# Delta-rule and attention stages without hardware loops, a key head's loads in four parts, and some decay factors ahead of their scans

**Profile.** One profiled execution on the slowest core, in us unless ns is written; L12 is line 12 of the kernel. 1 busy time (PEld: TensorE's weight loads), 2 busy tenths in 40 slices (PEclk: granted clock), 3 DMA queues, 4 the chain that ended last, 5 costly groups with the idle time before them and its releaser, 6 DMA issues. The chain is left out here.

```text
span 4952.8 us, 145582 instructions
## 1 busy us (share of the span) xinstructions
PE 4182.5 (84%) x62052; PEld 2732.9 (55%) x62052; DVE 3232.5 (65%) x6011; ACT 2130.0 (43%) x3774; POOL 1507.2 (30%) x1609
## 2 busy tenths in 40 slices
PE   7626886677767887997999999999999999779999
PEld 6515654323324664444676767676766767545555
DVE  6797644688887777744677777777777777531111
ACT  3446443644444554323554555555555555321111
POOL 1001100188893220000343433333433333212222
PEclk9869887888899998998999999999999999789999
DMA  0000000133341001001000000000000000031111
GB/s 32 18 26 10 0 12 19 46 116 114 123 141 45 1 1 33 20 0 39 18 20 21 20 21 20 21 20 21 21 23 21 20 20 4 8 115 49 53 54 45
DMA packets 70627, 174.60 MB, mean 35 GB/s; under 512 B 14322, under 2 KB 27636, under 8 KB 67444
## 3 DMA queue, kind: packets, MB, share of 16 engines
q1 hardware_dynamic: 70036, 165.96, 10.6%
HBM read 163.04 MB, written 2.88 MB: 34 GB/s over the span
## 5 line engine op out<-in xcount | busy, mean ns | idle before, releaser
L2416 POOL TENSOR_TENSOR dn_eb<-dn_ee,dn_cc 128x512 f32<-128x512 f32 x64 | 66.7, 1042 | 1119.6 <-DVE dn_cc L2530 1119.6
L2956 DVE TENSOR_TENSOR moe_hh<-moe_si,moe_pu 128x512 f32<-128x512 f32 x104 | 71.5, 688 | 450.5 <-PE moe_pu L2845 444.2
L1667 POOL TENSOR_TENSOR ssm_ub<-ssm_dtu,ssm_bcn 128x512 f32<-128x512 f32 x256 | 319.6, 1269 | 31.9 <-DVE ssm_ph L1726 29.1
L2123 PE MATMUL dn_bA<-core_XT,dn_w 128*128 128x512 f32 x512 | 274.3, 661 | 59.6 <-issue 41.3
L2460 DVE SCALAR_TENSOR_TENSOR core_XN<-dn_bA,dn_w,core_XN 128x504 f32<-128x504 f32 (+2 forms) x384 | 280.8, 731 | 44.0 <-ACT core_XN L2297 24.0
L1628 ACT ACTIVATE ssm_da<-core_XN,ssm_al 128x504 f32<-128x504 f32 x256 | 173.9, 683 | 253.5 <-DVE ssm_ph L1726 156.6
L1565 PE MATMUL ssm_py<-ssm_hc,core_ident 128*128 128x512 f32 x352 | 201.7, 675 | 74.6 <-DVE ssm_hc L1730 44.4
L2908 POOL TENSOR_TENSOR moe_hw<-moe_hh,moe_cb 128x512 f32<-128x512 f32 x100 | 126.7, 1267 | 451.5 <-DVE moe_hh L2956 392.3
L2889 ACT ACTIVATE moe_si<-moe_pg 128x512 f32<-128x512 f32 x104 | 62.1, 597 | 466.1 <-PE moe_pg L2845 466.1
L1726 DVE TENSOR_TENSOR_SCAN ssm_ph<-ssm_da,ssm_ub 128x512 f32<-128x512 f32 x176 | 214.7, 1220 | 47.6 <-ACT ssm_da L1628 25.5
L2255 PE MATMUL dn_po<-dn_wo,dn_cT 128*128 128x256 f32 x1024 | 240.8, 389 | 1.1 <-ACT dn_cT L2357 1.1
(11 more groups left out here) (515 smaller groups left out, 10511.3 us busy)
## 6 DMA issues: line engine op xcount, KB each, us to landing
ssm_bcn<-ssm_bct SPq DMA_DIRECT2D x128, 512.0 KB, 3.6
dn_cb<-dn_cum SPq DMA_DIRECT2D x32, 512.0 KB, 8.0
dn_w<-in_dn_w SPq DMA_DIRECT2D x16, 776.0 KB, 4.9
moe_cb<-moe_rows SPq DMA_DIRECT2D x64, 192.0 KB, 2.8
moe_w<-in_moe_w SPq DMA_DIRECT2D x26, 384.0 KB, 9.9
moe_cb<-moe_rows SPq DMA_DIRECT2D x64, 128.0 KB, 3.0
dn_wo<-in_dn_w SPq DMA_DIRECT2D x16, 256.0 KB, 3.7
moe_cb<-moe_rows SPq DMA_DIRECT2D x64, 64.0 KB, 2.6
```

The lines of the kernel that those rows point to most:

```text
L1667: pool.tensor_tensor(ub[u % NUB][:, :], dtu[q % 2][:, c, :], bcn[i % NB][:, 0, :], ALU.mult).then_inc(ub_ready, 1)
L2123: mm = pe.matmul(bank[:, :], wp[:, kc, gi * P:(gi + 1) * P], g.XT[:, kc, q * CH:(q + 1) * CH], start=kc == 0, stop=kc == DC - 1)
```

**Old kernel.**

- median of 3 runs: 4951.31 us (4946.84 to 4957.85)
- profiled execution: 4954.54 us, span 4952.8 us
- TensorE matmul busy: 4182.5 us, 84%
- VectorE busy: 3232.5 us, 65%
- ScalarE busy: 2130.0 us, 43%
- GpSimd busy: 1507.2 us, 30%
- mean granted TensorE clock: 0.926 of full speed
- instruction queues of the DMA: 464 packets, 7.60 MB and 127 packets, 1.04 MB

**Computes.**

```python
x = x + l0_attn(ln(x)); x = x + l0_xattn(...); x = x + l0_ffn(...)
x = x + l1_attn(ln(x)); x = x + l1_xattn(...); x = x + l1_ffn(...)
x = x + l2_attn(ln(x)); x = x + l2_xattn(ln(x), mask, ctx); x = x + l2_ffn(...)
x = x + l3_attn(ln(x)); x = x + l3_xattn(...); x = x + l3_ffn(...)

# the softmax attentions, per head
w = softmax(q @ k.T * scale + mask);  y = w @ v

# l2_attn: 512 channels, 16 states each, a scan over the tokens
dA = exp(A * dt);  dBu = dt * B * hs
h = dA_t * h + dBu_t;  y = sum_n(h * C_t)
y = (y + hs * D) * silu(gate)

# l3_attn: 16 key heads with two value heads each, keys and values of 128
state = state * exp(g_t)
delta = (v_t - k_t @ state) * beta_t
state = state + outer(k_t, delta);  out = q_t @ state
```

**Modification.** It does four things. The delta-rule and the attention stages lose their loops: every step and every tile is written out, with constant addresses, and a wait compares with a running total in place of taking the semaphore down. The sync engine's loads of a key head come in pieces, each after another step of TensorE: one half of the weights, the other half with nothing else, one half of the decay rows with the output weights, the other half of the decay rows. In the state-space part the exponentials of four units (20 to 23 of each 64) are computed before ScalarE's SiLU block into a buffer of their own, `dx`. There, too, fewer jobs run ahead of the first unit: the gate jobs Z of the first chunk move between the units, and the first two step sizes are added on VectorE instead of GpSimd. A fourth buffer `ub` is added.

```diff
 # attention, and the same in the delta rule
         def take(eng, sem, n=1):
-            eng.wait_ge(sem, n)
-            eng.sem_inc(sem, -n)
+            count = taken.setdefault(id(eng), {})
+            count[sem] = count.get(sem, 0) + n
+            eng.wait_ge(sem, count[sem])
...
-            tile(0, 0, 3, False)
-            tile(1, 1, 3, True)
-            with eng.Fori(1, NT // 2 - 2) as i2:
-                tile(i2 * 2, 0, 3, True)
-                tile(i2 * 2 + 1, 1, 3, True)
-            for t in range(NT - 4, NT):
-                tile(t, t % 2, NT - 1 - t, True)
+            for t in range(NT):
+                tile(t, t % 2, min(3, NT - 1 - t), t > 0)
 # delta rule
-            with eng.Fori(0, 7) as a8:
-                for k in range(8):
-                    step(k + 2, a8 * 2)
-                settle(eng)
-            for i in range(58, NSTEP + 2):
-                step(i, 0)
-            settle(eng)
+            for i in range(NSTEP + 2):
+                step(i)
...
-                with nc.sync.Fori(1, NKH // 2) as kh2:
-                    for u in range(2):
-                        row = a["dn_w"][bass.ds(kh2 * 2 + u, 1), :, :]
-                        load_w(u, row)
-                        load_cb(u, kh2 * 2 + u)
-                        load_wo(u, row)
+                for i in range(NSTEP):
+                    sp.wait_ge(g_ready, i + 1)
+                    kh, q = i // NCH + 1, i % NCH
+                    if q < 2 and 2 <= kh < NKH:
+                        load_w(kh, q)
+                    if q >= 2 and kh + 1 < NKH:
+                        load_cb(kh + 1, q - 2)
+                    if q == 2 and 2 <= kh < NKH:
+                        load_wo(kh)
 # state-space part
-    NB, NUB, NHC = 4, 3, 8
+    NB, NUB, NHC, NDX = 4, 4, 4, 4
-        ahead = [("H", 0), ("H", 1), ("H", 2), ("H", 3), ("S", 0), ("X", 0), ("X", 1), ("D", 0), ("D", 1), ("D", 2), ("D", 3),
-                 ("Z", 0), ("Z", 1), ("Z", 2), ("Z", 3)]
+        ahead = [("H", 0), ("H", 1), ("H", 2), ("H", 3), ("S", 0), ("X", 0), ("D", 0), ("X", 1), ("D", 1)]
+        AT.update({("Y", c): 3 + 3 * c for c in range(IC)})
...
+        silu_at = AT["S", 0]
+        apart = lambda u: 0 <= u % (IC * N) - silu_at < NDX
+        factor = lambda u: dx[:, u % (IC * N) - silu_at, :] if apart(u) else da[:, u % 2, :]
...
                     elif kind == "S":
+                        if q:
+                            for n in range(NDX):
+                                decay((q - 1) * IC * N + silu_at + n)
                         act.preload_act_table_set("silu_and_others")
...
+                    if apart(u):
+                        return
                     if u >= 2:
-                        act.wait_ge(scan_done, u - 1)
+                        act.wait_ge(scan_done, u - 1 - (NDX if apart(u - 2) else 0))
...
-                    if kind == "D":
+                    if kind == "D" and q * IC + c >= 2:
...
+                        if q * IC + c < 2:
+                            dve.wait_ge(sp_ready, c + 1)
+                            dve.drain()
+                            dve.tensor_tensor(dt[q][:, c, :], mm0[:, c, :], sa[:, c, :], ALU.add).then_inc(dt_ready, 1)
+                            dve.drain()
+                            dve.tensor_tensor(dtu[q][:, c, :], dt[q][:, c, :], hs[q][:, c, :], ALU.mult).then_inc(dtu_ready, 1)
```

More of the change, by code:

```diff
@@ L274, in attention, with schedule @@
         rows = lambda t: t.rearrange("p (c s) -> p c s", s=S)
+        taken = {}
         def take(eng, sem, n=1):
-            eng.wait_ge(sem, n)
-            eng.sem_inc(sem, -n)
-        def schedule(eng, first, tile):
+            count = taken.setdefault(id(eng), {})
+            count[sem] = count.get(sem, 0) + n
+            eng.wait_ge(sem, count[sem])
+        def schedule(first, tile):
             first()
-            tile(0, 0, 3, False)
-            tile(1, 1, 3, True)
-            with eng.Fori(1, NT // 2 - 2) as i2:
-                tile(i2 * 2, 0, 3, True)
-                tile(i2 * 2 + 1, 1, 3, True)
-            for t in range(NT - 4, NT):
-                tile(t, t % 2, NT - 1 - t, True)
+            for t in range(NT):
+                tile(t, t % 2, min(3, NT - 1 - t), t > 0)
         with nc.Block() as block:
@@ L302, in inputs @@
                     take(pool, xs_free)
-                    pool.tensor_copy(xs[:, :, :], (g.XT, g.CT)[p][:, :, bass.ds(i * P, P)]).then_inc(xs_ready, 1)
+                    pool.tensor_copy(xs[:, :, :], (g.XT, g.CT)[p][:, :, i * P:(i + 1) * P]).then_inc(xs_ready, 1)
                 def keys(k, p):
@@ L331, in tile @@
                             keys(par, 0)
-                schedule(nc.gpsimd, first, tile)
+                schedule(first, tile)
             @block.tensor
@@ L341, in project @@
                             mm = pe.matmul(bank[:, n * P:(n + 1) * P], wt[:, kc, c * P:(c + 1) * P],
-                                           src[:, kc, bass.ds(i * P, P)], start=kc == 0, stop=kc == DC - 1)
+                                           src[:, kc, i * P:(i + 1) * P], start=kc == 0, stop=kc == DC - 1)
                     mm.then_inc(done, 1)
@@ L480, in tile @@
                             scores(1 - par, p)
-                schedule(nc.tensor, first, tile)
+                schedule(first, tile)
                 finish()
@@ L568, in tile @@
                             values(0 if p == NP - 1 else 1)
-                schedule(nc.scalar, first, tile)
+                schedule(first, tile)
             @block.vector
@@ L608, in softmax @@
                     if p == 0:
-                        m = causal[:, :] if mask_dram is None else tile_of(mall, i)
+                        m = causal[:, :] if mask_dram is None else flat(mall[:, i:i + 1, :])
                         for r in range(4):
@@ L649, in finish @@
                     take(dve, y_ready)
-                    dve.tensor_tensor(tile_of(g.X, i), tile_of(g.X, i), pm[:, 0:D], ALU.add).then_inc(pm_free, 1)
+                    dve.tensor_tensor(flat(g.X[:, i:i + 1, :]), flat(g.X[:, i:i + 1, :]), pm[:, 0:D], ALU.add).then_inc(pm_free, 1)
                 def first():
@@ L682, in tile @@
                             turned(k, 1)
-                schedule(nc.vector, first, tile)
+                schedule(first, tile)
                 finish(NT - 1)
@@ L1413, in l2_attn @@
         ub = [s.sb(f"ub{k}", [P, CH]) for k in range(NUB)]
+        dx = s.sb("dx", [P, NDX, CH])
         hb = [s.sb(f"hb{k}", [P, CH]) for k in range(2)]
@@ L1439, in l2_attn @@
               ("Z", 3): 52}
+        AT.update({("Y", c): 3 + 3 * c for c in range(IC)})
         later = {("O", 0): ("D", 2), ("O", 1): ("D", 3)}
         def jobs_at(q, j):
+            if j[0] == "Y":
+                return None if q else (0, ("Z", j[1]))
             if j[0] == "O":
@@ L1447, in jobs_at @@
                 return q + 1, j
-        order = [(0, j) for j in ahead if j[0] != "S" and j not in later.values()]
+        order = [(0, j) for j in ahead if j[0] != "S"]
         for q in range(NQ):
@@ L1476, in schedule @@
             for j in ahead:
-                if j not in later.values():
-                    job(0, j)
+                job(0, j)
             for u in range(NU):
@@ L1536, in job @@
                     elif kind == "X":
-                        pe.wait_ge(hs_ready, IC * (q + 1))
                         cs = slice(0, R) if c == 0 else slice(R, R + 2 * N)
                         for kc in range(IC):
+                            pe.wait_ge(hs_ready, IC * q + kc + 1)
                             mm = pe.matmul(out[0:cs.stop - cs.start, :], wx[:, kc, cs], hs[q % 2][:, kc, :], start=kc == 0, stop=kc == IC - 1)
@@ L1573, in _, with decay @@
                 act.activation(al[:, :, :], al[:, :, :], ACT.Exp).then_inc(a_exp, 1)
+                def decay(u):
+                    k, n, cc = split(u)
+                    q, c = k // 2, k % 2 * 2 + cc
+                    act.activation(nb(factor(u))[:, :, 1:S], nb(dt[q % 2][:, c, :])[:, :, 1:S], ACT.Exp,
+                                   scale=al[:, n, c:c + 1]).then_inc(da_ready, 1)
                 def job(q, j):
@@ L1625, in unit @@
                         act.wait_ge(dt_ready, q * IC + c + 1)
+                    if apart(u):
+                        return
                     if u >= 2:
-                        act.wait_ge(scan_done, u - 1)
-                    act.activation(nb(da[:, u % 2, :])[:, :, 1:S], nb(dt[q % 2][:, c, :])[:, :, 1:S], ACT.Exp,
-                                   scale=al[:, n, c:c + 1]).then_inc(da_ready, 1)
+                        act.wait_ge(scan_done, u - 1 - (NDX if apart(u - 2) else 0))
+                    decay(u)
                 schedule(job, unit, lambda t: None, {"H": 5, "X": 4, "D": 6, "Z": 5})
@@ L1662, in unit @@
                     q, c, i = k // 2, k % 2 * 2 + cc, u // 2
+                    if u < 2:
+                        pool.wait_ge(dtu_ready, u + 1)
```

(88 more changed lines are left out.)

4 lines of the change are left out of this document (2 added, 2 removed).

**Effect.** New time over old: 0.9741, so faster.

The kernel after takes 4825.06 us (median of 4 runs, 4816.8 to 4828.26) against 4951.62 us before (median of 4, 4946.84 to 4957.85). The ratio is 0.9741 with a 95% interval of 0.9724 to 0.9758: 126.6 us less. The profiled execution took 4816.8 us, the shortest of the four, and its span is 137.8 us shorter than the one before, so sums taken from the two traces come out some 11 us larger than the difference of the medians.

A forecast was written before the change was run, and what follows sets the result against it. TensorE was taken to set the pace in the delta rule, VectorE in the state-space part, and a chain of engine waits in the attentions. Gains of 67 + 20 + 50 + 28 = 165 us gave 4786 us, range 4725 to 4850 us.

The forecast's parts named there:

- the four terms: Gains summed for the whole kernel: 67 us loop turns, 20 us spread loads, 50 us attentions, 28 us state-space part and start.
- the term of the state-space part: State-space part: four decay factors ahead of the SiLU block remove about 22 of 34.6 us of VectorE waits; 28 us with start.
- The loop's turn: Delta rule: each of seven turns costs 6.55 us idle and about 3.3 us of clock, near 10 us; 67 us taken.
- The reason given: Delta rule: straight code fetches no more instructions per step than the loop body, which already streams without a gap; supports 67 us.
- The spread loads: Delta rule: load bursts cost about 2.5 us for each of 14 heads, 35 us; spreading should give back 20 us.
- The strongest case against: Delta rule: each of 64 steps loses 3.6 us to a smaller burst, 230 us, ending about 5000 us; slower given 0.02.
- The attentions: Three attentions: dropping every wait's second instruction and the loop turns saves 1 us a tile over 48 tiles, 50 us.
- The large wait of ScalarE: Attentions: ScalarE sat 120.9 us in front of the exponentials, though most of that waits for results.
- The shorter start: State-space part: the shorter start gives perhaps 6 us more, included in the 28 us.
- the largest term: Delta rule: removing the loop's seven turns, 67 us.

**Why the prediction was right, and where a term was off.**

The forecast was 4786 us with a range of 4725 to 4850 us; measured were 4825.06 us, faster by 2.6%. The direction held and the time lies in the range. Three of the four terms came within 12 us of what they measured; the term of the state-space part was twice what it measured.

The main cause of the 126.6 us is the delta rule without its loop and with its loads spread. In the two traces that part fell from 2003.0 to 1923.9 us, 79.1 of 137.8 us. With the loads put back into one burst and the steps still written out it took 1947.8 us: 55.2 us are the loop's, 23.9 us the burst's. The three attentions written out gave another 44.2 us and the state-space part 13.5 us. Each of these is a difference of two traces and good to some 5 to 7 us.

- The loop's turn was read as about 10 us (6.55 us of TensorE idle and 3.3 us of clock in one stretch), seven times, 67 us. The price per turn was right: with three turns of sixteen steps in place of seven of eight, the part lost 38.1 us, 9.5 us per turn (8 us by the medians of the two kernels). The count was off. Seven passes have six branches back, and in the stretch at the loop's end the loss is 2.5 us idle and 1.8 us of clock, as at a place where semaphores are only taken down. That would be 61 us, and 55.2 us were measured.
- The reason given was that the straight code needs no more instructions fetched per step than the loop body. Nothing here speaks against it: TensorE has no gap in ordinary stretches after, and the queues of instructions moved 8.03 and 1.12 MB in the whole kernel after, against 7.60 and 1.04 MB before, the attentions' written-out tiles included.
- What the forecast did not see is that a third of the turn or more was not the branch. With the steps written out and the loads in one burst, but the semaphores taken down every eight steps, the part grew by 30.4 us and the median by 40 us, 3.4 to 4.4 us at each of nine places. From the 9.5 us of a turn this leaves 5 to 6 us that come only with the branch. The sum does not close: six times 6 us is 36 us, but only 24.8 us (55.2 - 30.4) remain for it. Some 6 us of this gap lie in the bursts, which cost more without the loop: the stretches that hold them lose about 23 us of idle time in all, against 17 us before. The other 6 us are unexplained.
- The spread loads were put at 20 us, out of 35 us that the bursts were to cost (2.5 us each, the mean of the three stretches looked at), and brought 23.9 us. That this came so near is in part luck: over all 14 stretches with a burst the kernel before lost 17 us of idle time and some 7 us of clock, 1.7 us each. The price of a burst was too high in the forecast, and the part of it that comes back too low. The strongest case against, that four smaller pieces would each cost as much as the burst, did not come about: after the change no stretch of 30 us in the middle of the part has more than 1.0 us of idle time, and the clock stays at 1.00 in all of them.
- The attentions were put at 1 us a tile, 50 us, and brought 44.2 us. With the tiles written out but the second instruction back behind every wait they were 32.4 us slower than after, so most of the gain is that instruction: 51 ns on TensorE, 913 times. The remaining 11.8 us are turns and addresses together. The large wait of ScalarE that the forecast quoted, 120.9 us ahead of the exponentials, fell by 9 us only; as it said, most of that waits for results.
- The state-space part was put at 28 us and brought 13.5 us. This is the step that failed: 22 us were to come from four factors computed ahead of the SiLU block, by taking away VectorE's waits for them. The waits did go, from 34.6 to 5.4 us. Without the factors ahead the part took 600.7 us against 590.8 us with them, 9.9 us, of which 2.6 us lie ahead of the first scan, where the factors do nothing; between the first scan and the last they brought 5.6 us. There the account closes. VectorE waited 20.1 us less for factors (25.5 to 5.4 us). But 8 us came back as longer scans: 16 scans on the new buffer took 27.6 us, 1.73 us each, in place of 1.22 us, because that buffer lies in SBUF, where the old one lies in PSUM. And 6.3 us came back as idle time ahead of the scans for which the trace names no releaser (9.8 to 16.1 us). With no new buffer and the old one moved to SBUF the scans that write PSUM took 1905 ns on average and the part grew by 171 us to 771.7 us, which shows that the place is the reason. The GpSimd products beside them were lengthened as well, the longest from 1.31 to 2.19 us.
- The shorter start was put at 6 us. Between the first statistics and the first scan the trace after has 44.1 us in place of 51.2 us, and the one without factors ahead 46.7 us, so the start itself gave 4.5 to 7 us. With everything else of the change but the factors ahead the whole part was 3.6 us shorter. That holds, besides the start, the gate jobs moved between the units, the fourth `ub` buffer, and four `hc` buffers in place of eight, which the diff shows and its description leaves out; none of these was tried alone.

On the scans: the page "SBUF — State Buffer" of the Trainium skill (section "SBUF: two separate sides") says that a VectorE instruction with two SBUF inputs and a GpSimd instruction that reads SBUF take turns on a shared pair of ports, each for its whole length. The runs agree: of a scan with both inputs in SBUF and a product that overlapped in time, the one that began later was longer, by up to 1.0 us, and ended some 1.1 us after the other (a scan begun at 984.18 us took 1.99 us beside a product that ended at 985.09 us).

On the turn: the page "Advanced Engine Details and Errata" of the Trainium skill (section "ISA Cache") gives TensorE a cache of 128 KB for instructions, in lines of 16 KB that hold 256 each. By that an estimate of the loop body, about 11,300 instructions of TensorE for eight steps (46595 matmuls and as many weight loads in nearly 66 steps), would not fit, and the body of two tiles of the first attention, some 540 (134 matmuls and as many weight loads in a tile), would. The traces go with it, since the delta rule's turn was 9.5 us, 5 to 6 us of it with the branch alone, and the first attention's turn 0.45 us (10.47 us for a tile with a turn, 10.02 us without); that the missing lines are the reason was not tried by itself.

**What to carry to other kernels.**

Measure a loop's turn as the loss in a stretch that holds it against one that doesn't, idle time and clock both, and count the branches back, which are one fewer than the passes; counted so, the largest term comes to 61 us, where 55.2 us were measured. A running total in a wait saves the instruction that takes the semaphore down; on TensorE 913 of these at 51 ns are 46.6 us, of which 32.4 us showed in the time. Before a result is moved ahead into a new buffer, look in which memory that buffer lies: here 20 us of waits taken away were worth 6 us between the first scan and the last, since its readers were slowed.

**What the runs showed of the hardware that was not expected.**

- A semaphore instruction costs 51 ns on TensorE's queue against 17 ns on ScalarE's and GpSimd's and 21 ns on VectorE's. With some 17 of them in a row (0.9 us) at a place where the other engines took theirs down too, TensorE was idle for 2.2 us.
- A stretch of 30 us with a gap of 2 us in TensorE's work had a mean granted clock of 0.94 at times and of 1.00 at others; one with a gap of 6 us had 0.89 (0.83 once) in every case. The first matmul behind such a gap took 1.22 us where others take 0.59 us, the lower clock level of 1.2 GHz where the stretches around it are at 2.4 GHz.
- A scan of 512 columns with both operands in SBUF took anything from 1.20 to 2.24 us; with one of them in PSUM it stayed between 1.20 and 1.23 us all the time.
